# Windowed-attention block of a macaron network: scores with queries on partitions, P transposed on VectorE and moved by DMA, feed-forward on pairs of tiles

## What was changed

- Scores: the masks and the layout change so that the 128 queries of a tile lie on the partitions and each head has 64 key columns; two neighbouring banks hold the 16 heads.
- q is no longer normalised on GpSimd. The reciprocal norm (with the factor 8 in the k tables) becomes the per-partition `scale` of the exponential, and minus the maximum times it the `bias`. So there are 16 exponentials of 128x64, one for each head, straight from PSUM, in place of a subtraction on VectorE and 2 exponentials of 128x512.
- P is transposed in blocks of 32x32 on VectorE (2 instructions a tile) and put in place by 8 DMAs of 64 KB; TensorE's 8 transposes of P and ScalarE's 4 copies of them go.
- In the first block, everything from the output projection on (projection, layer norm, feed-forward, residuals) works on two tiles at once, with 256 columns in place of 128. Gelu, and with it the change of ScalarE's tables, comes once per two tiles. The second block keeps single tiles.
- The two sine products of a rotary part become one instruction; the two row maxima of a tile become one.
- One tile-layer of the second block computes keys and values only.
- All step lists and the bank assignment are new; a step of the first block is now a pair of tiles.

```diff
+UNIT = 2
+P_MOVES = 8
...
-        pT = sb("pT", [P, PPH, 2, 2, 2, 2, WINDOW])
+        neg = sb("neg", [P, 2, PAIRS])
+
+
+        pt = xT[:, T // 2:T // 2 + HALVES * BANK].rearrange("p (e h j q) -> p e h j q", e=2, h=HALVES, q=WINDOW)
+        pT = sb("pT", [P, TILE // WINDOW, HALVES, HEADS_PER_HALF, WINDOW])
...
-                done(pe, norm_done[h], b)
-                bank = take_bank(pe, b.bank.q[h], (qt_done[h], b.n + 2))
+                done(pe, rope_done[h], b)
+                bank = take_bank(pe, b.bank.q[h], after(qt_done[h], b))
                 transpose(bank, qk[:, h, :]).then_inc(tq_done[h], 1)
...
+                out = [banks[b.bank.s + i] for i in range(2)]
+                which = 0 if b.first else 1 if b.t % 2 else 1 + b.t // 2
+                cols = slice(h * PPH * 2 * WINDOW, (h + 1) * PPH * 2 * WINDOW)
+                for i in range(2):
+                    rows = slice(DH * i, DH * (i + 1))
+                    nc.tensor.matmul(out[i][:, cols].rearrange("p (j k) -> p j k", k=2 * WINDOW), spreadb[rows, :],
+                                     maskb[rows, which, :].unsqueeze(1).broadcast_to([DH, PPH, 2 * WINDOW]),
+                                     start=True, stop=False, skip_group_check=True)
+                for pr, w, i in itertools.product(range(h * PPH, (h + 1) * PPH), range(TILE // WINDOW), range(2)):
+                    rows = slice(DH * i, DH * (i + 1))
                     last = nc.tensor.matmul(
-                        out[i][place:place + WINDOW, j * P + u * 64:j * P + u * 64 + 64],
-                        qT[rows, pr, WINDOW * w:WINDOW * (w + 1)], kT[rows, pr, WINDOW * w:WINDOW * w + 64],
-                        start=False, stop=(j == PPH - 1 and u == 1), skip_group_check=True)
+                        out[i][WINDOW * w:WINDOW * (w + 1), pr * 2 * WINDOW:(pr + 1) * 2 * WINDOW],
+                        qT[rows, pr, WINDOW * w:WINDOW * (w + 1)], kT[rows, pr, WINDOW * w:WINDOW * (w + 2)],
+                        start=False, stop=pr % PPH == PPH - 1, skip_group_check=True)
...
-            def transpose_p(c, h):
-                done(pe, pn_done[h], c)
-                bank = take_bank(pe, c.bank.p[h], (pt_done[h], c.n + 2))
-                transpose(bank, pb[:, h, :]).then_inc(tp_done[h], 1)
...
+                bank = take_bank(pe, d.bank.o[h], after(ot_done[h], d))
+                for j, wl, i in itertools.product(range(PPH), range(2), range(2)):
+                    src = vt if wl else vs
                     last = nc.tensor.matmul(
-                        banks[d.bank.o[wl]][64 * i:64 * i + 64, pr * 64:(pr + 1) * 64],
-                        src[:, pr // PPH, first_col:first_col + DH],
-                        pT[:, j, wl, s, i, :, :].rearrange("p u q -> p (u q)"),
+                        bank[DH * i:DH * (i + 1), j * P:(j + 1) * P].rearrange("p (u w q) -> p u w q", u=2, w=2)[:, :, wl, :],
+                        src[:, h, j * P + i * DH:j * P + (i + 1) * DH],
+                        pT[:, :, h, i * PPH + j, :].rearrange("p (u w) q -> p u w q", w=2)[:, :, wl, :],
                         start=True, stop=True, skip_group_check=True)
-                last.then_inc(pv_done, 1)
-
-            def project_out(d):
+                last.then_inc(pv_done[h], 1)
...
-                    last = nc.tensor.matmul(bank[:, 0:TILE], wo[:, d.L % 2, pr, :], oT[:, pr, :],
+                    last = nc.tensor.matmul(bank[:, 0:d.width], wo[:, d.L % 2, pr, :], oT[:, pr, 0:d.width],
...
                 use_tables("natural_log_exp_and_others")
-                done(act, sub_done[h], c)
-                nc.scalar.activation(pb[:, h, :], pb[:, h, :], ACT.Exp, scale=QK_SCALE).then_inc(exp_done[h], 1)
+                done(act, neg_done, c)
+                before(act, pt_done[h], c)
+                for i, j in itertools.product(range(2), range(PPH)):
+                    pr = h * PPH + j
+                    last = nc.scalar.activation(heads(pb[:, h, :])[:, i * PPH + j, :],
+                                                heads(banks[c.bank.s + i][:, :])[:, pr, :], ACT.Exp,
+                                                bias=neg[:, i, pr:pr + 1],
+                                                scale=inv[:, c.n % 2, 2 * pr + i:2 * pr + i + 1])
+                last.then_inc(exp_done[h], 1)
...
-            def place_p(c, i):
-                done(act, tp_done[i], c)
-                before(act, pv_done, c)
-                for u in range(2):
-                    last = nc.scalar.activation(
-                        pT[64 * u:64 * u + 64, :, :, :, i, u, :],
-                        banks[c.bank.p[i]][64 * u:64 * u + 64, :].rearrange("p (j w s q) -> p j w s q",
-                                                                           w=2, s=2, q=WINDOW),
-                        ACT.Copy)
-                last.then_inc(pt_done[i], 1)
...
-                    last = nc.scalar.activation(gate[0:n, k, :], banks[f.bank.gate][0:n, k * TILE:(k + 1) * TILE],
+                    last = nc.scalar.activation(gate[0:n, k, 0:f.width], hidden_part(f, 0, k, n),
                                                 ACT.Gelu, bias=bias[0:n, f.L % 2, 3 + k:4 + k])
...
-                tb = tab[:, i // 2 * 2 + 1, :]
-                half = DH // 2
-                for o in range(2):
-                    last = nc.vector.tensor_tensor(
-                        heads(sinp[:, i, :])[:, :, o * half:(o + 1) * half],
-                        heads(banks[a.bank.qk[i]][:, :])[:, :, (1 - o) * half:(2 - o) * half],
-                        over_heads(tb[:, o * half:(o + 1) * half], half), ALU.mult)
-                last.then_inc(sin_done[i], 1)
+                halves = heads(banks[a.bank.qk[i]][:, :]).rearrange("p h (o d) -> p h o d", o=2)
+                table = tab[:, i // 2 * 2 + 1, :].rearrange("p (o d) -> p o d", o=2).unsqueeze(1)
+                nc.vector.tensor_tensor(heads(sinp[:, i, :]).rearrange("p h (o d) -> p h o d", o=2), halves[:, :, ::-1, :],
+                                        table.broadcast_to([P, HEADS_PER_HALF, 2, DH // 2]), ALU.mult)\
+                    .then_inc(sin_done[i], 1)
...
-            def less_max(c, h):
-                done(dve, max_done[h], c)
-                before(dve, tp_done[h], c)
-                nc.vector.tensor_tensor(heads(pb[:, h, :]), heads(banks[c.bank.s[h]][:, :]), per_head(mx[:, h, :]),
-                                        ALU.subtract).then_inc(sub_done[h], 1)
+            def row_max(c):
+                for h in range(HALVES):
+                    done(dve, s_done[h], c)
+                before(dve, neg_done, c)
+                nc.vector.tensor_reduce(mx[:, :, :], psum[:, c.bank.s:c.bank.s + 2, :].rearrange("p i (j k) -> p i j k", k=2 * WINDOW),
+                                        AX_X, ALU.max).then_inc(max_done, 1)
+
+            def minus_max(c):
+                done(dve, max_done, c)
+                done(dve, root_done, c)
+                for h in range(HALVES):
+                    before(dve, exp_done[h], c)
+                nc.vector.scalar_tensor_tensor(neg[:, :, :], mx[:, :, :], -1.0,
+                                               inv[:, c.n % 2, 0:HEADS].rearrange("p (j i) -> p i j", i=2),
+                                               ALU.mult, ALU.mult).then_inc(neg_done, 1)
...
+            def transpose_p(c, h):
+                done(dve, pn_done[h], c)
+                dve.wait_ge(p_moved, c.m * P_MOVES * 16)
+                nc.vector.transpose(pt[:, :, h, :, :].rearrange("p e j q -> p j e q"),
+                                    pb[:, h, :].rearrange("p (j e q) -> p j e q", e=2, q=WINDOW)).then_inc(pt_done[h], 1)
...
-            def normalise_qk(a, i):
-                done(pool, rope_done[i], a)
+                nc.gpsimd.tensor_tensor(ln_inv[:, 0:len(e.tiles)], ln_var[:, 0:len(e.tiles)],
+                                        minus_half[:, 0:len(e.tiles)], ALU.pow).then_inc(ln_root_done, 1)
+
+            def normalise_k(a, h):
+                done(pool, rope_done[2 + h], a)
                 done(pool, root_done, a)
                 hold(pool)
-                nc.gpsimd.tensor_tensor(heads(qk[:, i, :]), heads(qk[:, i, :]), per_head(rnorm[:, i, :]),
-                                        ALU.mult).then_inc(norm_done[i], 1)
+                nc.gpsimd.tensor_tensor(heads(qk[:, 2 + h, :]), heads(qk[:, 2 + h, :]), per_head(rnorm[:, a.n % 2, 2 + h, :]),
+                                        ALU.mult).then_inc(norm_done[2 + h], 1)
...
+            def move_p(c):
+                for h in range(HALVES):
+                    done(sp, pt_done[h], c)
+                    before(sp, pv_done[h], c)
+                for w in range(TILE // WINDOW):
+                    tokens = slice(WINDOW * w, WINDOW * (w + 1))
+                    for e in range(2):
+                        g = (w + e - 1) % (TILE // WINDOW)
```

(179 more changed lines are left out.)

1253 lines of the change are left out of this document (607 added, 646 removed).

## The program it belongs to

```python
for i in range(6):
    x = attn_layer(shift_tokens(x), Wqkv[i], q_scale[i], k_scale[i], Wo[i]) + x
    x = ffn_layer(shift_tokens(x), ln_g[i], ln_b[i], W1[i], b1[i], W2[i], b2[i]) + x
# attn_layer, 16 heads of 64, window 32:
q = l2norm(q) * qs;  k = l2norm(k) * ksc          # then rotary with scales on both
sim = einsum('bhwie,bhwje->bhwij', bq, bk2) * 8.0  # bk2: own window and the one before, 64 keys
attn = softmax(where(mask, -max, sim));  out = einsum('bhwij,bhwje->bhwie', attn, bv2)
# ffn_layer: layer norm, 128 -> 2 x 341, a * gelu(gate), 341 -> 128
# whole:
x = x + 0.5 * local_block(layernorm(x))
x = x + causal_attention(layernorm(x))
x = x + 0.5 * local_block(layernorm(x))
```

## The kernel as it stood

| | |
|---|---|
| time, median of 3 runs | 2082.4 us (2080.0 to 2176.8) |
| profiled execution: time / span | 2080.7 us / 2078.9 us |
| spans of the 8 cores | 2069.0 to 2078.9 us, granted clock 0.977 to 0.984 |
| PE / PEld busy | 1971.1 us (95%) / 1690.1 us (81%) |
| DVE / ACT / POOL busy | 1782.1 us (86%) / 1670.3 us (80%) / 1730.2 us (83%) |
| DMA | 112.5 MB, mean 54 GB/s |

### Profiler output for the unedited kernel

The page is one execution under the profiler, slowest core; times in us unless marked ns, Lnnn a source line. Parts: engine busy times, 40 slices in busy tenths (PEclk is TensorE's granted clock), DMA queues, the critical chain, the costliest instruction groups (busy, mean ns, idle before and its releaser), DMA issues. The chain is left out here.

```text
span 2078.9 us, 88244 instructions; the slowest of 8 cores (2069.0 to 2078.9 us)
## 1 busy us (share of the span) xinstructions
PE 1971.1 (95%) x32727; PEld 1690.1 (81%) x32727; DVE 1782.1 (86%) x4317; ACT 1670.3 (80%) x3210; POOL 1730.2 (83%) x2192
## 2 busy tenths in 40 slices
PE   4999999999999999999999999999999789987887
PEld 3788888888888888888888888888886567776776
DVE  6899899999999999999999999999984679777874
ACT  1799888988989988898898998888884368776774
POOL 4999888998889988899988998899971489877863
PEclk7999999999999999999999999999999999999998
DMA  6111212112121121211212112211211021121111
GB/s 169 38 41 44 73 49 58 44 51 71 41 70 42 44 75 45 62 43 50 72 41 71 41 43 81 55 46 42 73 41 29 1 61 54 43 81 58 49 47 27
DMA packets 69065, 112.51 MB, mean 54 GB/s; under 512 B 9914, under 2 KB 39362, under 8 KB 66979
## 3 DMA queue, kind: packets, MB, share of 16 engines
q1 hardware_dynamic: 68644, 106.86, 18.1%
HBM read 46.93 MB, written 0.13 MB: 23 GB/s over the span
## 5 line engine op out<-in xcount | busy, mean ns | idle before, releaser
L1221 POOL TENSOR_TENSOR qk<-raw,scratch 128x512 f32<-128x512 f32 x468 | 599.8, 1282 | 59.9 <-PE bank L347 42.4
L1260 POOL TENSOR_TENSOR qk<-qk,inv 128x512 f32<-128x512 f32 x468 | 480.0, 1048 | 0.2 <-POOL inv L1248 0.2
L628 ACT ACTIVATE scratch<-bank 128x512 f32<-128x512 f32 x468 | 268.0, 595 | 168.4 <-PE bank L337 152.4
L335 PE MATMUL bank<-w_hi,x_hi 128*128 128x512 f32 x702 | 336.0, 479 | 21.6 <-issue 7.5
L919 DVE TENSOR_TENSOR scratch<-bank,tab 128x256 f32<-128x256 f32 x936 | 345.2, 410 | 2.9 <-issue 0.6
L928 DVE TENSOR_REDUCE sums<-scratch 128x8 f32<-128x512 f32 x468 | 315.4, 676 | 15.9 <-ACT scratch L628 12.3
L909 DVE TENSOR_TENSOR raw<-bank,tab 128x512 f32<-128x512 f32 x468 | 317.0, 679 | 0.4 <-ACT scratch L628 0.3
L1266 POOL TENSOR_TENSOR scratch<-scratch,rinv 128x512 f32<-128x512 f32 x234 | 243.1, 1043 | 76.3 <-DVE rinv L951 47.2
L617 ACT ACT_TABLE_LOAD x230 | 295.1, 1283 | 6.6 <-issue 2.5
L347 PE MATMUL bank<-identf,qk 128*128 128x128 f32 x1872 | 285.7, 278 | 10.2 <-POOL qk L1260 5.2
L336 PE MATMUL bank<-w_lo,x_hi 128*128 128x512 f32 x702 | 283.0, 403 | 0.0
(11 more groups left out here) (163 smaller groups left out, 3665.8 us busy)
## 6 DMA issues: line engine op xcount, KB each, us to landing
v_area<-v_area SPq DMA_DIRECT2D x234, 192.0 KB, 3.3
wraw<-w_qkv_dram SPq DMA_DIRECT2D x12, 1536.0 KB, 8.2
v_area<-v_area SPq DMA_DIRECT2D x105, 128.0 KB, 2.3
trig_sb<-trig_dram SPq DMA_DIRECT2D x96, 128.0 KB, 3.3
wo<-w_o_dram SPq DMA_DIRECT2D x12, 512.0 KB, 4.6
w<-w_dram SPq DMA_DIRECT2D x12, 341.0 KB
w<-w_dram SPq DMA_DIRECT2D x12, 128.0 KB
xm<-x_t_dram SPq DMA_DIRECT2D x1, 1024.0 KB, 5.7
```

The lines of the kernel that those rows point to most:

```text
L335: nc.tensor.matmul(out[:, :], hi, w_part(w_hi, a.L, k), start=True, stop=False)
L1221: nc.gpsimd.tensor_tensor(qk[:, i, :], cosp[:, i, :], sinp[:, i, :], ALU.add).then_inc(rope_done[i], 1)
L1260: nc.gpsimd.tensor_tensor(heads(qk[:, i, :]), heads(qk[:, i, :]), per_head(rnorm[:, i, :]), ALU.mult).then_inc(norm_done[i], 1)
```

## Forecast, written ahead of the run

The prediction took three engines near 14 us per tile-layer, TensorE and ScalarE tied, to bound the first block at 14.6 us. Sum: 2082 - 96 (first block) - 10 (second block) + 10 (pipeline) = 1986 us; predicted 1985, range 1900 to 2065.

## On the chip

Slower: a run takes 4.3% more time than it did.

| | before | after |
|---|---|---|
| time, median | 2082.4 us | 2170.5 us (2165.3 to 2174.9, 4 runs) |
| ratio to before | | 1.0431 (95% interval 1.0413 to 1.0449) |
| span of the profiled core | 2078.9 us | 2163.4 us |

The account below looks back on a forecast made before the run.

Parts of the forecast that it names:

- None packs perfectly: 14.6 us: First block: with three engines near 14 us, a tile-layer was to take 14.6 us, 1.0 us saved.
- the 96 us gained in the forecast: First block: 1.0 us saved on each of 96 tile-layers.
- TensorE falls to 13.8 us: First block, per tile-layer: TensorE drops from 15.6 us by losing P's transposes (1.2 us) and 0.6 us through pairs.
- The estimate of 0.6 us for 256 columns: TensorE, output projection and about 3 us more of network: 256 columns were to save 0.6 us per tile-layer.
- Sixteen exponentials at 320 ns (5.1 us): ScalarE, per tile-layer: 16 exponentials of 128x64 estimated at 320 ns each, from 363 ns for a 128x128 one.
- the terms listed there: ScalarE's 13.9 us less copies 2.4, big exponentials 1.2, table load 1.3, gelu overheads 0.3, plus exponentials 5.1; forecast 14.1 us.
- Transposes at the price of the subtractions (678 ns): VectorE: the new transposes were taken to cost the same 678 ns as the subtractions they replace.
- 14.5 less 1: VectorE, per tile-layer: 14.5 us before, with about 1 us saved by working on pairs.
- Second block: a wash, or 10 us better: Second block, a chain of latencies: losses offset TensorE's gains, and one lighter tile-layer saves some 10 us.
- take back what TensorE gives: Second block: the DMA of P and the serial exponentials were to cancel the time TensorE saves.
- Filling and emptying the pipeline of pairs: 10 us: Pipeline of tile pairs: filling and emptying it was to cost about 10 us.
- The way to the other side: VectorE: a strided 32x32 transpose at 2.5 us, not 0.68, means 17 us per tile-layer, about 2210 us; no separate chance given.

## Review

### Why the prediction was wrong

Main cause: the new softmax path is longer, and the kernel's fixed lists tie TensorE to it. Sixteen exponentials of 128x64 per tile (4.9 us) and eight DMAs for P (5 to 7 us of issue, 2.9 us of landing) lie between a tile's scores and its P times V. The exponentials also lie ahead of the copy of k and hold the banks that the next tile's transposes and scores want: 25 waits of TensorE in 1000 us end 0.1 us behind the last exponential. With four wide exponentials (norm and maximum not applied) the kernel took 2096.1 us, with one DMA for the same bytes about 2141 us, with both 2039.9 us, against 2170.5 us for the change and 2082.4 us before. So these two forms cost 131 us together; without them the changed kernel is 2.0% faster than before. It is then not a kernel with the right output: norm and maximum would have to be applied elsewhere, at a price that no run has, and P would need its blocks in place.

- **The sign.** Forecast 1985 us, 4.7% faster, range 1900 to 2065, with 0.10 for slower. Measured 2170.5 us, 4.3% slower.
- **"None packs perfectly: 14.6 us"**, the step that failed. The pace per tile-layer was taken as the largest busy time of an engine (14.1 us) plus 0.5 us of loss. Measured 16.2 us, with no engine over 93% busy: TensorE had 14.96 us of work and 1.2 us of waiting. Two things were wrong in it. TensorE's own work, 14.96 us, is already more than 14.6, so even perfect packing would have saved 0.75 us and not 1.0. And the sums of busy time said nothing of the ring from scores over maximum, exponentials and copy of k to the next scores. The kernel before hid its own ring behind a TensorE that was never idle (599.6 of 600 us). The change takes work from TensorE and makes the exponentials of a tile 3.8 us longer (1.1 to 4.9 us), of which it gives back 1.3 us by the subtractions that stood ahead of them. Of the 96 us gained in the forecast, none came: the pace cost 43 us. The two long pieces decide the sign: the kernel without them is faster than before.
- **TensorE falls to 13.8 us.** Measured 14.96: 0.75 us saved and not 1.8. The transposes of P are gone, but their group's busy time overlaps its neighbours'. Counting only by how much the end of TensorE's stream advances, transposes went from 2.8 to 2.0 us per tile-layer (0.7 saved and not 1.2). The estimate of 0.6 us for 256 columns was wrong altogether: a record of 128 columns advances the stream by 112 ns, one of 256 by 217 ns, so in pairs there are half as many matmuls at twice the price, and output projection and feed-forward together took 4.3 us before and 4.5 us after.
- **ScalarE, VectorE and GpSimd.** Sixteen exponentials at 320 ns (5.1 us) were forecast and 307 ns (4.9 us) measured; ScalarE came to 13.7 us where 14.1 was forecast; the terms listed there (13.9 - 2.4 - 1.2 - 1.3 - 0.3 + 5.1) in fact add up to 13.8. By the Trainium skill, "ScalarE: Activation LUTs", section "What ACT_TABLE_LOAD costs", an activation takes 186 ns plus 0.833 ns per column, 93 ns more for each per-partition pointer operand, and neighbours overlap by 93 ns: an estimate of 332 ns for 64 columns with two pointers and 306 ns for 256 columns with none. The trace agrees roughly, with 307 and 318 ns. Transposes at the price of the subtractions (678 ns) measured 702 ns. VectorE came to 14.5 us where 14.5 less 1 was forecast; part of this is 836 ns for a cast that took 258 ns before.
- **Second block: a wash, or 10 us better.** Measured 21 us worse. That the DMA and the exponentials "take back what TensorE gives" was right in direction and too small. With one DMA alone this block took 2.8 us less, with wide exponentials alone 24.7 us less, with both edits 33.5 us less: here too the exponentials are the larger part.
- **Filling and emptying the pipeline of pairs: 10 us.** Measured about 20 us.
- **The way to the other side** was named as a strided 32x32 transpose of 2.5 us. The transposes cost 0.70 us each; the kernel got slower by another way, which the forecast had as a loss of 0.5 us per tile-layer.

Not shown: how much of the 74 us that wide exponentials bring back comes from the shorter ring and how much from ScalarE's smaller load; how the seven other us per layer (246.2 measured with both edits, 239 if TensorE never waited) divide between VectorE's list and the rest, and whether another order of the lists would keep TensorE fed with the exponentials as they are. Moving the gate matmuls ahead of one transpose, the one attempt on TensorE's list, made it 55 us slower: their bank was read out only behind the same exponentials.

### What to carry to other kernels

When a software pipeline in fixed lists is bound by one engine that is never idle, taking work from that engine can uncover the longest ring of waits; price the ring (latency from one tile's scores to the next tile's, through every in-order list that it shares) and not only each engine's sum. A softmax step of two instructions that becomes 16 per-head instructions can leave the engine's total where it was (13.9 us of ScalarE per tile-layer before, 13.7 after) and still sit whole in that ring, and every bank that it reads stays taken until its last one. Before moving work ahead of a wait, look who reads the bank that this work takes. Count the DMAs of a data move as serial issue time on the queue's engine: eight pieces of 64 KB cost here more than twice the time of one piece of 512 KB (about 5.6 us of issue and 2.9 us to landing, against 3.1 us). But the time comes back only where nothing else holds the next step: alone, the single DMA was worth 29 us, and TensorE's waits moved on to the exponentials.

### What the runs showed of the hardware

- A VectorE instruction can wait for a GpSimd one that is already running. In the kernel with the change all 62 casts of x_hi between 400 and 1400 us began while GpSimd's 128x512 addition ran, and 59 of them ended 80 to 87 ns after it did, whatever their start: 207 to 1306 ns for the same work, 836 ns in the mean. Before, nearly all met the end of a short GpSimd instruction (one column), and they took 258 ns in the mean. With the cast moved behind the 16-column negation, whose two inputs lie in SBUF, the wait passed to the negation (332 to 725 ns): all 62 ended 30 to 37 ns after a running GpSimd instruction did. The Trainium skill, "SBUF — State Buffer", section "SBUF: two separate sides", says that VectorE and GpSimd share a port pair as an exclusive lock for a whole instruction, taken by VectorE in its two-port modes or, against a GpSimd instruction that reads SBUF, with two SBUF inputs. The trace agrees: ends at 80 to 87 ns and at 30 to 37 ns behind the GpSimd instruction are those of a wait for a whole instruction.
- SyncE took 4.9 to 7.1 us (median 5.6, about 0.7 us each) to issue eight DMAs of 64 KB, and one transfer of all 512 KB landed 3.1 us after its issue.
- fp32 matmuls of 128 rows cost TensorE by the column: 112 ns per record at 128 columns, 217 ns at 256, at a granted clock of 1.00.
